# Sparse feed-forwards: weight layout, weight split, layer norm and mask rewritten

## The edit

- The host lays gate, up and down weights out in the order in which SBUF holds them (a partition's columns contiguous, tile by tile j).
- The weight split moves from a stage of its own into the main part: up and gate of half q=0 first, of q=1 behind the first turned rows, the down weights behind the first gates (ScalarE rounds, GpSimd subtracts, where VectorE did before). The low parts are written over the loaded weights.
- Statistics are made per batch (batches 0 and 1 around the first splits, 2 and 3 behind the first products), the normalisation moves from VectorE to ScalarE, with a shift that GpSimd makes.
- The mask: instead of split, lead and four keeps with two multiplies, a count (any0 + both0), plus and minus (count with first), and four operations that compare and multiply at once.
- The weights of mha are placed below the region that the feed-forward's weights occupy. (The rows, bo_rows and is_hi tiles of mha are placed at the top of SBUF for it; that part of the diff is cut.)

```diff
--- before.py
+++ after.py
@@ -68,12 +68,12 @@
-    def __init__(self, nc, name, ahead, place):
+    def __init__(self, nc, name, ahead, place, under=0):
         self.nc, self.name, self.ahead = nc, name, ahead
         self.come = nc.alloc_semaphore(name + "_ahead")
         self.loads = {}
-        self.end = nc.sbuf_usable_end // 32 * 32
+        self.end = nc.sbuf_usable_end // 32 * 32 - under
         self.size = self.size_ahead = nc.sbuf_usable_end - self.end
         place(self)
@@ -85,6 +85,10 @@
         if part in self.ahead:
             self.size_ahead = self.size
         return self.nc.alloc_sbuf_tensor_at(f"{self.name}_nat_{n}", shape, F32, offset=self.end)
+
+    def rounded(self, n, shape):
+
+        return self.nc.alloc_sbuf_tensor_at(f"{self.name}_{n}", shape, F32R, offset=self.at[n])
     def hold(self, ctx, when, size):
@@ -215,6 +219,56 @@
         for t in tiles:
             mean, rstd = (y[:, bass.ds(b * TB + t, 1)] for y in (self.mean, self.rstd))
             dve.tensor_scalar(out(t), rows(t), mean, rstd, ALU.subtract, ALU.mult).then_inc(self.done, 1)
+
+
+class Norm:
+
+
+    STEPS = TB + 3
+
+    def __init__(self, nc, ctx, name, c):
+        self.c = c
+        sb = lambda n, s, d=F32: ctx.enter_context(nc.sbuf_tensor(f"{name}_{n}", s, d))
+        self.steps = nc.alloc_semaphore(f"{name}_steps")
+        self.var, self.inv, self.shifted, self.done = (nc.alloc_semaphore(f"{name}_{n}") for n in ("var", "rstd", "shifted", "xn"))
+        self.stats, self.both = sb("stats", [P, NT, 6]), sb("both", [P, NT, 2])
+        self.apart, self.mean, self.var_eps, self.rstd, self.shift = (
+            sb(n, [P, NT]) for n in ("apart", "mean", "var_eps", "rstd", "shift"))
+
+    def dve_stats(self, dve, b, rows):
+
+        tiles = slice(b * TB, (b + 1) * TB)
+        for t in range(b * TB, (b + 1) * TB):
+            dve.bn_stats(self.stats[:, t, :], rows(t)).then_inc(self.steps, 1)
+        half = D // 2
+        even, odd = (self.stats[:, tiles, 3 * i + 1:3 * i + 3] for i in range(2))
+        apart, mean, both = self.apart[:, tiles], self.mean[:, tiles], self.both[:, tiles]
+        dve.wait_ge(self.steps, b * self.STEPS + TB)
+        dve.tensor_tensor(both, even, odd, ALU.add)
+        dve.tensor_tensor(apart, even[:, :, 0], odd[:, :, 0], ALU.subtract).then_inc(self.steps, 1)
+        dve.wait_ge(self.steps, b * self.STEPS + TB + 1)
+        dve.tensor_scalar(mean, both[:, :, 0], -0.5, None, ALU.mult)
+        dve.tensor_tensor(apart, apart, apart, ALU.mult).then_inc(self.steps, 1)
+        dve.wait_ge(self.steps, b * self.STEPS + TB + 2)
+        dve.scalar_tensor_tensor(out=apart, in0=apart, scalar=half / 2, in1=both[:, :, 1],
+                                 op0=ALU.mult, op1=ALU.add).then_inc(self.steps, 1)
+        dve.wait_ge(self.steps, b * self.STEPS + TB + 3)
+        dve.tensor_scalar(self.var_eps[:, tiles], apart, 1.0 / D, LN_EPS, ALU.mult, ALU.add).then_inc(self.var, 1)
+
+    def pool(self, pool, b):
+        tiles = slice(b * TB, (b + 1) * TB)
+        pool.wait_ge(self.var, b + 1)
+        pool.tensor_tensor(self.rstd[:, tiles], self.var_eps[:, tiles], self.c.minus_half[:, 0:TB],
+                           ALU.pow).then_inc(self.inv, 1)
+        pool.wait_ge(self.inv, b + 1)
+        pool.tensor_tensor(self.shift[:, tiles], self.mean[:, tiles], self.rstd[:, tiles], ALU.mult).then_inc(self.shifted, 1)
+
+    def act_normal(self, act, b, out, rows):
+
+        act.wait_ge(self.shifted, b + 1)
+        for t in range(TB):
+            shift, rstd = (y[:, bass.ds(b * TB + t, 1)] for y in (self.shift, self.rstd))
+            act.activation(out(t), rows(t), ACT.Identity, bias=shift, scale=rstd).then_inc(self.done, 1)
 class Turned:
@@ -623,11 +677,16 @@
 def ffn_weights(w):
     def place(self):
-        self.up = {m: self.sb(m, m, [P, KD, FI]) for m in "gu"}
-        self.down = self.sb("d", "d", [P, GB, 4 * D])
+        self.at = {}
+        self.up = {}
+        for m in "gu":
+            self.up[m] = self.sb(m, m, [P, KD, FI])
+            self.at[m + "_lo"] = self.end
+        self.down = self.sb("d", "d", [P, GB * 4, D])
+        self.at["d_lo"] = self.end
         for m, source in zip("gu", ("w_gate", "w_up")):
-            self.loads[m] = [(self.up[m][:], w[source].rearrange("(k p) f -> p k f", p=P))]
-        self.loads["d"] = [(self.down[:], w["w_down"].rearrange("(q p j) d -> p q (j d)", q=GB, j=4))]
+            self.loads[m] = [(self.up[m][:], w[source])]
+        self.loads["d"] = [(self.down[:], w["w_down"])]
     return place
@@ -636,45 +695,19 @@
     with ExitStack() as outer:
         sb = lambda n, s, d=F32: outer.enter_context(nc.sbuf_tensor(f"{name}_{n}", s, d))
-        up = {m: [sb(f"{m}_hi", [P, KD, FI], F32R), sb(f"{m}_lo", [P, KD, FI], F32R)] for m in "gu"}
-        down = [sb("d_hi", [P, GB * 4, D], F32R), sb("d_lo", [P, GB * 4, D], F32R)]
-        ln = LayerNorm(nc, outer, name + "_ln", c)
-        with ExitStack() as ctx:
-            weights.hold(ctx, "now", weights.size)
-            nat, nat_d = weights.up, weights.down
-            loaded = {m: nc.alloc_semaphore(f"{name}_loaded_{m}") for m in "gud"}
-            s_hi = nc.alloc_semaphore(name + "_w_hi")
-
-            parts = [(nat[m][:, k, q * 4 * P:(q + 1) * 4 * P].rearrange("p (g j) -> p j g", j=4),
-                      *[x[:, k, q * 4 * P:(q + 1) * 4 * P].rearrange("p (j g) -> p j g", j=4) for x in up[m]])
-                     for m in "gu" for k in range(KD) for q in range(GB)]
-            parts += [(nat_d[:, q, :].rearrange("p (j d) -> p j d", j=4), *[x[:, 4 * q:4 * q + 4, :] for x in down])
-                      for q in range(GB)]
-            part_of = "g" * (KD * GB) + "u" * (KD * GB) + "d" * GB
-            with nc.Block() as block:
-                @block.sync
-                def _(sp):
-                    for m in "gud":
-                        weights.load(sp, m, loaded[m])
-
-                @block.scalar
-                def _(act):
-                    for i, (src, hi, lo) in enumerate(parts):
-                        weights.wait(act, part_of[i], loaded[part_of[i]])
-                        act.activation(hi, src, ACT.Copy).then_inc(s_hi, 1)
-
-                @block.gpsimd
-                def _(pool):
-                    ln.pool(pool)
-
-                @block.vector
-                def _(dve):
-                    ln.dve_stats(dve, lambda t: c.x[:, t, :])
-                    for i, (src, hi, lo) in enumerate(parts):
-                        dve.wait_ge(s_hi, i + 1)
-                        dve.tensor_tensor(lo, src, hi.bitcast(F32), ALU.subtract)
-
-        following.hold(outer, "ahead", following.size_ahead)
+        weights.hold(outer, "all", max(weights.size, following.size_ahead))
+        up = {m: [sb(f"{m}_hi", [P, KD, FI], F32R), weights.rounded(f"{m}_lo", [P, KD, FI])] for m in "gu"}
+        down = [sb("d_hi", [P, GB * 4, D], F32R), weights.rounded("d_lo", [P, GB * 4, D])]
+        ln = Norm(nc, outer, name + "_ln", c)
+        nat, nat_d = weights.up, weights.down
+        loaded = {m: nc.alloc_semaphore(f"{name}_loaded_{m}") for m in "gud"}
+        s_up_hi, s_up_lo, s_down_hi, s_down_lo = (nc.alloc_semaphore(f"{name}_{n}") for n in ("up_hi", "up_lo", "down_hi", "down_lo"))
+
+        UP_PARTS = 2 * KD
+        def up_parts(q):
+            cols = slice(q * 4 * P, (q + 1) * 4 * P)
+            return [(m, nat[m][:, k, cols], *[y[:, k, cols] for y in up[m]]) for m in "gu" for k in range(KD)]
+
         ctx = outer
         sem = lambda n: nc.alloc_semaphore(f"{name}_{n}")
         g_bank, u_bank, out_bank = c.bank[0:2], c.bank[2:4], c.bank[4:6]
@@ -684,20 +717,21 @@
         mag = sb("mag", [P, 4, S])
         big, small = sb("big", [P, 2, S]), sb("small", [P, 2, S])
         first = sb("first", [P, 2, S], BF16)
-        both0, any0, split = (sb(n, [P, S], BF16) for n in ("both0", "any0", "split"))
-        lead = sb("lead", [P, 2, S], BF16)
-        keep = sb("keep", [P, 4, S], BF16)
+        both0, any0, count = (sb(n, [P, S], BF16) for n in ("both0", "any0", "count"))
+        plus, minus = (sb(n, [P, 2, S], BF16) for n in ("plus", "minus"))
         hs = [[sb(f"h_hi{q}", [P, 4, S], F32R), sb(f"h_lo{q}", [P, 4, S], F32R)] for q in range(GB)]
         half_out = sb("half_out", [P, TB, D])
         s_gu, s_silu, s_h, s_mag, s_hm, s_hi, s_lo = (sem(n) for n in ("gu", "silu", "h", "mag", "hm", "h_hi", "h_lo"))
         s_mask, s_down, s_half = sem("mask"), sem("down"), sem("half")
-        MASK_STEPS = 9
+        MASK_STEPS = 8
         rows2 = lambda b, i: c.x[:, bass.ds(b * TB + 2 * i, 2), :].rearrange("p t d -> p (t d)")
         with nc.Block() as block:
             @block.sync
             def _(sp):
+                for m in "gud":
+                    weights.load(sp, m, loaded[m])
                 following.load_ahead(sp)
             @block.tensor
@@ -717,6 +751,8 @@
                 def project(b, q, fresh=False):
```

(93 more changed lines are left out.)

## What the kernel has to compute

```python
def _L1_ffn_ref(x, w_gate, w_up, w_down):
    def _sparsify_2to4(h):
        B, S, I = h.shape
        g = h.reshape(B, S, I // 4, 4)
        a = jnp.abs(g)
        _, idx = jax.lax.top_k(a, 2)
        pos = jnp.arange(4)
        mask = (pos == idx[..., 0:1]) | (pos == idx[..., 1:2])
        return (g * mask.astype(g.dtype)).reshape(B, S, I)
    h = silu(einsum('bsh,hi->bsi', x, w_gate)) * einsum('bsh,hi->bsi', x, w_up)   # 256 -> 1024
    return einsum('bsi,ih->bsh', _sparsify_2to4(h), w_down)                        # 1024 -> 256

x = x + 0.5 * _L0_ffn_ref(_layernorm(x), ...)     # moe
x = x + _L0_attn_ref(_layernorm(x), ...)          # mla
x = x + 0.5 * _L0_ffn_ref(_layernorm(x), ...)     # moe
x = x + 0.5 * _L1_ffn_ref(_layernorm(x), ...)     # ffn0
x = x + _L1_attn_ref(_layernorm(x), ...)          # mha
x = x + 0.5 * _L1_ffn_ref(_layernorm(x), ...)     # ffn1
```

## The kernel as it stood

| | before |
|---|---|
| time, median of 3 runs | 2499.75 us (2497.45 to 2501.93) |
| profiled execution, its own time | 2506.43 us |
| span of the profile | 2504.7 us |
| TensorE busy (whole span) | 2275.9 us, 91% |
| VectorE busy | 1769.7 us, 71% |
| ScalarE busy | 1255.4 us, 50% |
| GpSimd busy | 844.3 us, 34% |
| last feed-forward, first statistics to the end | 2306.75 to 2504 us |
| first product of the first feed-forward / of the last | 1258.8 / 2329.43 us |

### Profiler output for the unedited kernel

The page is one execution under the profiler, slowest core; times in us unless marked ns, Lnnn a source line. Parts: engine busy times, 40 slices in busy tenths (PEclk is TensorE's granted clock), DMA queues, the critical chain, the costliest instruction groups (busy, mean ns, idle before and its releaser), DMA issues. The chain is left out here.

```text
span 2504.7 us, 42996 instructions
## 1 busy us (share of the span) xinstructions
PE 2275.9 (91%) x14510; PEld 2087.4 (83%) x14510; DVE 1769.7 (71%) x3691; ACT 1255.4 (50%) x2924; POOL 844.3 (34%) x1048
## 2 busy tenths in 40 slices
PE   6999988999999987999789779999999999997796
PEld 5888867989898977888667679989989998996585
DVE  5445446878787876555579668877877887887695
ACT  3223245767676763333334346655655665665442
POOL 2000013323232211000014436655655665664343
PEclk8999978999999997999889889999999999999898
DMA  8000020000000003000020110000000000001001
GB/s 222 1 1 0 1 61 11 0 11 0 10 0 0 1 0 109 1 1 0 1 68 0 30 48 1 0 1 1 0 0 1 0 0 1 1 0 51 1 1 34
DMA packets 40112, 41.77 MB, mean 17 GB/s; under 512 B 11010, under 2 KB 37396, under 8 KB 39444
## 3 DMA queue, kind: packets, MB, share of 16 engines
q1 hardware_dynamic: 40020, 40.60, 5.3%
HBM read 34.83 MB, written 2.10 MB: 15 GB/s over the span
## 5 line engine op out<-in xcount | busy, mean ns | idle before, releaser
L525 ACT ACTIVATE moe_silu<-bank 128x512 f32<-128x512 f32 x112 | 67.1, 599 | 344.7 <-PE bank L60 344.7
L553 DVE TENSOR_TENSOR moe_h<-moe_silu,bank 128x512 f32<-128x512 f32 x112 | 76.9, 687 | 221.1 <-ACT moe_silu L525 220.6
L1857 POOL TENSOR_TENSOR mha_raw<-mha_raw,mha_cos 128x256 f32<-128x256 f32 x256 | 197.1, 770 | 102.1 <-DVE mha_part L1878 102.1
L1859 POOL TENSOR_TENSOR mha_raw<-mha_raw,mha_part 128x256 f32<-128x256 f32 x256 | 205.5, 803 | 20.1
L1801 ACT ACTIVATE mha_raw<-bank 128x384 f32<-128x384 f32 x256 | 120.3, 491 | 162.1 <-PE bank L1717 102.0
L1878 DVE TENSOR_TENSOR mha_part<-mha_raw,mha_sin 128x256 f32<-128x256 f32 x256 | 134.0, 542 | 89.1 <-ACT mha_raw L1801 89.0
L58 PE MATMUL bank<-mha_wqkv_hi,mha_xT_hi 128*128 (+1 forms) x512 | 181.7, 355 | 1.6 <-DVE mha_xT_lo L254 1.6
L1442 POOL TENSOR_TENSOR mla_q_sin<-mla_q,mla_sin 128x128 f32<-128x128 f32 x128 | 56.1, 459 | 360.3 <-ACT mla_q L1370 360.2
L59 PE MATMUL bank<-mha_wqkv_lo,mha_xT_hi 128*128 (+1 forms) x512 | 174.1, 340 | 0.0
L60 PE MATMUL bank<-mha_wqkv_hi,mha_xT_lo 128*128 (+1 forms) x512 | 174.0, 340 | 0.0
L815 POOL TENSOR_TENSOR ffn_h_lo<-ffn_h,ffn_h_hi 128x512 fp32r<-128x512 f32 x64 | 96.6, 1541 | 211.7 <-ACT ffn_h_hi L776 211.7
(11 more groups left out here) (339 smaller groups left out, 8194.0 us busy)
## 6 DMA issues: line engine op xcount, KB each, us to landing
moe_nat_g<-in_L_ffn_exp_wg SPq DMA_DIRECT2D x2, 1408.0 KB, 11.6
moe_nat_u<-in_L_ffn_exp_wu SPq DMA_DIRECT2D x2, 1408.0 KB, 7.3
moe_nat_d<-in_L_ffn_exp_wd SPq DMA_DIRECT2D x4, 704.0 KB, 8.3
mla_batch<-mla_down SPq DMA_DIRECT2D x4, 640.0 KB, 3.2
x<-in_L_attn_hidden_states SPq DMA_DIRECT2D x1, 2048.0 KB, 8.4
mla_nat_o<-in_L_attn_w_o SPq DMA_DIRECT2D x1, 2048.0 KB, 9.9
ffn_nat_g<-in_L_ffn_w_gate SPq DMA_DIRECT2D x2, 1024.0 KB, 5.4
ffn_nat_u<-in_L_ffn_w_up SPq DMA_DIRECT2D x2, 1024.0 KB, 7.5
```

Of the source, the lines that this page charges most:

```text
L1857: pool.tensor_tensor(mine, mine, cos[:, t, :].unsqueeze(1).broadcast_to([P, 2, DK]), ALU.mult).then_inc(s_cos, 1)
L1859: pool.tensor_tensor(raw[:, t, 0:QK], raw[:, t, 0:QK], part[:, t, :], ALU.add).then_inc(s_qk, 1)
```

## Measured

Change in run time: -0.94%.

| | before | after |
|---|---|---|
| time, median | 2500.84 us (2497.45 to 2511.27, 4 runs) | 2478.57 us (2476.97 to 2481.74, 4 runs) |
| ratio | | 0.9906, 95% interval 0.9890 to 0.9921 |
| span of the profiled execution | 2504.7 us | 2478.1 us |
| TensorE busy | 2275.9 us | 2273.6 us |
| VectorE busy | 1769.7 us | 1748.8 us |

What follows compares the result with a forecast made beforehand. TensorE was taken to set the pace in the sparse feed-forwards' loop, with waits at start and end on the path. Net starts 9, ends 5.5 and loop 3 sum to 17.5 us, so 2482 us, between 2468 and 2493.

Steps and rivals of the forecast that it cites:

- the loop: Loop of both sparse feed-forwards: TensorE sets the pace; the removed normalisation gives about 1.5 us in each, 3 in the sum.
- the ends: TensorE's wait for the last low halves, 8.1 us: the shorter mask saves about 2.5 to 3 us at each end.
- the time given back in the first round: Statistics of batches 2 and 3 precede the first mask and TensorE waits for products behind it: 5 us lost per feed-forward.
- the starts: TensorE's 21.7 us wait for normalised rows: less VectorE work ahead saves 9 us in the last feed-forward, 10 in the other.
- the collision with GpSimd: Rival: GpSimd's power steps and down split slow VectorE, costing TensorE 13 us per feed-forward; with slower mask multiplies, 2507 us; slower 0.05.
- a first quarter ready 1.07 us earlier: At each end, the mask's multiply of 1.75 plus 0.68 becomes four of 0.68, so its first quarter is ready 1.07 us earlier.

## Looking back

### Why the prediction was right, and which of its terms were off

The change made the kernel faster by 0.94% (0.79 to 1.10): 2478.6 us against 2482 forecast, inside 2468 to 2493. The direction and the places held; the loop was sized at less than half, the ends at two thirds, and the time given back in the first round was too small and only half explained.

The measured gain has two main causes. Work taken from ahead of the first product, a shorter weight split and fewer statistics, shortened the two starts by 20.1 us, of which 12.0 came back in the first rounds (from the first product to the turned rows of batch 1): 8.0 us net, where 9 were forecast. And VectorE's mask became shorter: with the old mask put back into the changed kernel the time rose by 13.4 us, to 2492.0, and that kernel was 10 us faster than the kernel before. The ends and the loop, where the mask acts, gave 15.1 us by the stages where 8.5 were forecast. So the mask, added to the rest, brings the larger part of the net gain (alone in the kernel before it brought 6 to 11 us), and the prediction had the larger part in the starts.

**The start, the largest gain of one stage.** The prediction said that TensorE waits some 21 us at the start of each sparse feed-forward for VectorE's statistics and weight split, and that 10 and 9 us of it would go. The first product came 12.0 us earlier in the first feed-forward (21.7 to 9.75 us after the first statistics) and 8.1 us in the last (22.7 to 14.6), 20.1 against 19. Its parts: the contiguous layout by itself shortened a start by 3.0 us (21.7 to 18.8), since the eight up parts of the split follow each other every 0.62 us instead of every 1.0. Putting the whole split back ahead of the first product cost 3.2 us (12.9 against 9.75). Of the remaining 5.8 us, 4.2 are the statistics by VectorE's timeline: its first weight part starts 2.3 us after the first statistics instead of 6.5, with four tiles (1.41 us) ahead of it instead of sixteen (5.33). The stage border and the normalisation have the rest; no run tells these apart. In the last feed-forward less is won because ScalarE waits for the weights: its first rounding starts 5.6 us after the first statistics, its third, of the up weights, 8.05 us after them, and no reordering gets ahead of that.

The weights before the change were read at every fourth float, 16 bytes apart, and ScalarE's rounding of 128x512 took 1.10 us against 0.62 contiguous. The Trainium skill (SBUF — State Buffer, "Door 1: The DMA port swizzle") says that SBUF is read in lines of 16 bytes and that each step to a new line costs extra; the traces agree, 1.07 us against 0.68 on VectorE for one part by itself.

**The first round, given back, and by more than was said.** The prediction gave back 5 us per feed-forward because the statistics of batches 2 and 3 now precede the first mask. Measured: 5.5 and 6.5 us, 12.0 instead of 10. The cause was named only by half. Moving those statistics into idle gaps of VectorE left the wait (5.1 us, against 4.4) and won 2.9 us by the medians, hardly more than their spread, because GpSimd's down split (5.8 us) then fell on two comparisons of VectorE and made 3.4 us of each instead of 1.2. With the split taken off GpSimd and the statistics left, the wait was 4.4 us as before. Only with both moved did the wait fall to 0.7 us and the kernel to 2467.0 us, 11.6 us below the changed one. Part of the price is not the wait but what follows it: the 12 matmuls behind the 4.4 us ran at a granted clock of 0.53, near 1.2 GHz, and took 5.3 us, where 26 matmuls took 5.8 us at 1.00 (2.4 GHz) without the wait. Of the 5.5 and 6.5 us given back, 3.9 in each feed-forward are waiting and 1.6 and 2.7 are the same matmuls taking longer. The prediction did not have this term; that it had a rough 5 us anyway was luck of size. It did name the collision with GpSimd as the way to a slower kernel, at 13 us per feed-forward; all that was given back came to about half of that. (That rival's 2507 us is 25 above the forecast, of which the dearer collision makes 16; for the other 9 it gave no working.)

On the collision the Trainium skill (SBUF — State Buffer, "SBUF: two separate sides") says that VectorE operations with two SBUF inputs and GpSimd operations that read SBUF lock the same pair of ports and that the loser stands still for a whole instruction. The trace agrees in kind: 3.4 us for an operation of 1.2, beside one of 2.9.

**The loop, too small, and for a wrong reason.** The prediction read TensorE's 35.48 us of 37 as "TensorE sets the pace, work taken from VectorE returns little" and gave 1.5 us per feed-forward, from the removed normalisation. Measured 3.2 and 3.7, 6.8 instead of 3, over two periods in each feed-forward that gained in different ways.

The last period (from the turned rows of batch 2 to those of batch 3) fell from 36.9 to 35.1 us. It held 34.8 us of TensorE, so 2.1 us (2.3 in the first feed-forward) were waits, and it was VectorE's chain that made them: they fell to 0.55. The mask alone does this: with the new mask alone, and the normalisation still on VectorE, the period was 34.96 us, and with only the normalisation put back into the changed kernel 35.1 us. With only the mask put back it was 35.87, so without the new mask the rest of the change would have brought about 1 us.

The middle period (batch 1 to batch 2) fell from 35.3 and 35.8 to 33.94 us, and not because TensorE waited less: it was idle for 3.9 and 4.6 us in the kernel before and for 4.6 in the changed one. Its 155 matmuls took 31.4 and 31.2 us at a granted clock of 0.95, and 29.3 at 1.00. In the last feed-forward of the kernel before, waits of 2.1 and 2.7 us were followed by this stretch at a granted clock of 0.50, the lower level (1.2 GHz); in the changed kernel waits of 2.1 and 2.6 us at the same places were not:

```profile
2367.51:2370.50 2.99, 2.99 (x8) 2.34 (x7) 2.92 (x7) 0.00 (x0) 0.00 (x0) 0.50 0.02 5
```

Where such a stretch falls changed between the two feed-forwards of one kernel, and with it the period: 33.7 and 35.3 us with the mask alone, 33.9 and 35.5 with both loads moved. So this half of the loop's gain, 1.3 and 1.9 us, can't be put down to the mask or to the normalisation; why the stretch is missing in the changed kernel is open.

**The ends, too small.** The prediction gave 2.5 to 3 us at each end (the stage from the turned rows of batch 3 on), from a mask shorter by 1.2 us and a first quarter ready 1.07 us earlier. Measured 3.7 and 4.5, 8.2 instead of 5.5. TensorE's wait for the last low half fell from 8.1 to 4.8 us, 3.3 where 2.5 to 3 were forecast. The terms of the prediction counted one mask; the rest comes from the mask ahead of the last, behind which TensorE's wait for a product fell from 1.5 to 0.5 us in the same stage. With the old mask put back the two waits were 7.5 and 1.3 us and the ends took 3.7 and 3.3 us more.

**The sum.** Forecast 19 - 10 + 5.5 + 3 = 17.5 us; the stages of the two profiles give 20.1 - 12.0 + 8.2 + 6.8 = 23.1, the medians 22.3. What stays open: the mask alone on the kernel before gained 6 to 11 us by its ratio, while its stages gained some 15 us; 3.9 us of the difference is the longer attention block of the profiled execution, and the profiled execution of the kernel before was 5.6 us above its median; what is left is not explained. The parts also don't add up as if they were independent: the mask was worth 13.4 us in the changed kernel.

### What to carry to other kernels

Where work is moved out of a prologue, ask what it lands on: here two loads, the statistics on VectorE and a split on GpSimd, each filled the same wait, so that removing the statistics won 2.9 us at most and removing both 11.6 us. Before calling a loop bound by the engine with a 96% busy share, take one exact period and subtract: here 2.1 of 36.9 us were idle, and a shorter chain on another engine won 1.6 of them. Then compare TensorE's busy time and granted clock too, and both places where the code runs: a period here differed by 1.6 us between two places of the same kernel, with the place where a stretch at the lower clock fell, and that is not what an edit did. Lay static weights out so that the first pass over them is contiguous.

### What the runs showed of the hardware

- A wait of 4.4 us of TensorE was followed by 5.4 us at a granted clock of 0.53, in which 12 matmuls over 512 columns took 5.3 us, where 26 took 5.8 us at full clock; a wait of 0.7 us left the clock at 1.00.
- Shorter waits were followed by the lower clock too, but not each time: waits of 2.1 and 2.7 us, some 8 us apart, were followed within a microsecond by 3.0 us at a granted clock of 0.50 in the kernel before; waits of 2.1 and 2.6 us at the same places left it at 1.00 in the changed kernel.
- A minimum or a comparison of VectorE over 128x1024 floats in SBUF took 1.2 us alone and 3.4 us while GpSimd subtracted 128x1024 floats (2.9 us each).
- Four statistics with the six small operations behind them held VectorE for 2.25 us, of which 1.40 are the statistics themselves.
